# One-hot matrices of two attention sums made by GpSimd instead of VectorE

### What does this kernel compute?

```python
def gatv2_layer(x, Wl, Wr, att, bias, src, dst, n_nodes, heads, ch, concat):
    xl = (x @ Wl).reshape(n_nodes, heads, ch)
    xr = (x @ Wr).reshape(n_nodes, heads, ch)
    m = xl[src] + xr[dst]
    e = jax.nn.leaky_relu(m, NEG_SLOPE)
    logits = jnp.einsum('ehc,hc->eh', e, att)
    mx = jax.ops.segment_max(logits, dst, num_segments=n_nodes)
    ex = jnp.exp(logits - mx[dst])
    denom = jax.ops.segment_sum(ex, dst, num_segments=n_nodes)
    alpha = ex / denom[dst]
    out = jax.ops.segment_sum(alpha[:, :, None] * xl[src], dst, num_segments=n_nodes)
```

### What does the change do?

Where all four tiles of a group are read back (the first two layers), GpSimd makes the one-hots, with one tensor-scalar instruction for each tile, and VectorE none. With 1 head the instruction is the one that VectorE ran; with 4 heads one instruction of VectorE on a group becomes four of GpSimd. The buffers and waits stay. The fourth block's layer, which has K = 2, keeps VectorE.

```diff
--- before.py
+++ after.py
@@ -1334,6 +1334,7 @@
     TS = ex.shape[1] // H
     on_act = {1: 0, 4: 2, 8: 1}[H]
     K = kept.shape[2]
+    by_pool = K == S
     with ExitStack() as es:
         sb = k.alloc(es)
         k.begin()
@@ -1366,8 +1367,8 @@
             eng.wait_ge(reloaded.sem(i), reloaded.at(i))
 
         def pool():
-            if K == S:
-                return
+            if by_pool:
+                return mark_by_pool()
             for i in range(G):
                 if i >= R:
                     gp.wait_ge(summed.sem, summed.at(i - R + 1))
@@ -1389,10 +1390,10 @@
             for i in range(G + 2):
                 if i >= 2:
                     add(i - 2)
-                if i < G:
+                if i < G and not by_pool:
                     mark(i)
-                    if H > 1:
-                        weigh(i)
+                if i < G and H > 1:
+                    weigh(i)
                 if i == 0:
                     vec.memset(acc[:, 0, :], 0.0).then_inc(cleared.sem, cleared.up())
             vec.wait_ge(added.sem, added.at(T))
@@ -1452,14 +1453,22 @@
         def mark(i):
             if i >= 3:
                 vec.wait_ge(summed.sem, summed.at(i - 2))
-            if H == 1:
+            t = S * i
+            onehots(k, oh[:, t % (3 * S):t % (3 * S) + 4, :], dl, t).then_inc(marked.sem, marked.up())
+
+        def mark_by_pool():
+
+            for i in range(G):
+                if i >= 3:
+                    gp.wait_ge(summed.sem, summed.at(i - 2))
                 for t in range(S * i, S * i + S):
-                    ins = vec.tensor_scalar(oh[:, t % (3 * S), :], k.iof[:, :], dl[:, t:t + 1], ex[:, t:t + 1],
-                                            ALU.is_equal, ALU.mult)
-            else:
-                t = S * i
-                ins = onehots(k, oh[:, t % (3 * S):t % (3 * S) + 4, :], dl, t)
-            ins.then_inc(marked.sem, marked.up())
+                    place = oh[:, t % (3 * S), :]
+                    if H == 1:
+                        ins = gp.tensor_scalar(place, k.iof[:, :], dl[:, t:t + 1], ex[:, t:t + 1], ALU.is_equal,
+                                               ALU.mult)
+                    else:
+                        ins = gp.tensor_scalar(place, k.iof[:, :], dl[:, t:t + 1], None, ALU.is_equal)
+                ins.then_inc(marked.sem, marked.up())
 
         def weigh(i):
             wait_rows(vec, i)
```

### Where does the old version spend its time?

The page is one execution under the profiler, slowest core; times in us unless marked ns, Lnnn a source line. Parts: engine busy times, 40 slices in busy tenths (PEclk is TensorE's granted clock), DMA queues, the critical chain, the costliest instruction groups (busy, mean ns, idle before and its releaser), DMA issues. The chain is left out here.

```text
span 8344.7 us, 74634 instructions
## 1 busy us (share of the span) xinstructions
PE 5030.7 (60%) x21298; PEld 3478.2 (42%) x21299; DVE 4141.7 (50%) x8674; ACT 1505.0 (18%) x4674; POOL 3680.9 (44%) x3998
## 2 busy tenths in 40 slices
PE   1267757467765885444666412289973577564796
PEld 0155435345544543333343311168852233243564
DVE  9767679666688523433111491011135444697322
ACT  1021147211111310000111100000011122263110
POOL 0156640266611775663666686710021556373012
PEclk8588879788898897676777655589955555597898
DMA  5056645166654033332332321033421333264212
GB/s 225 20 163 202 201 141 183 58 197 203 200 171 131 7 117 92 92 91 70 88 87 82 48 64 29 10 104 141 139 71 52 97 107 113 75 181 143 64 31 64
DMA packets 490307, 907.92 MB, mean 109 GB/s; under 512 B 119217, under 2 KB 329483, under 8 KB 480067
## 3 DMA queue, kind: packets, MB, share of 16 engines
q1 hardware_dynamic: 344467, 607.93, 21.7%
q0 software_dynamic: 145456, 295.22, 13.7%
HBM read 638.16 MB, written 264.08 MB: 108 GB/s over the span
## 5 line engine op out<-in xcount | busy, mean ns | idle before, releaser
L169 PE MATMUL ps<-g,oh 128*128 128x265 f32 (+3 forms) x3520 | 952.8, 421 | 664.1 <-DVE oh L1234 278.6
L173 POOL DMA_INDIRECT g<-xl_g,src_m x880 | 846.4, 962 | 555.6 <-issue 236.5
L169 PEld LDWEIGHTS ps<-g,oh 128*128 128x128 f32 x3520 | 697.5, 207 | 919.0 <-DVE oh L1234 419.2
L173 POOL DMA_INDIRECT attr<-attr_rows,ids x440 | 450.8, 1025 | 583.6 <-SPq L129 356.5
L169 PE MATMUL ps<-g,ident 128*128 128x256 f32 x1760 | 560.9, 445 | 238.0 <-issue 228.2
L173 POOL DMA_INDIRECT wide<-gat_rows,src_n x536 | 508.2, 948 | 370.2 <-issue 154.4
L169 PE MATMUL ps<-w,hT 128*128 (+2 forms) x1808 | 505.3, 427 | 161.9 <-ACT hT L2809 138.0
L173 POOL DMA_INDIRECT g<-hx_rel,xtyp x440 | 429.6, 976 | 247.6 <-issue 130.3
L169 PEld LDWEIGHTS ps<-g,ident 128*128 128x128 f32 x1760 | 371.6, 223 | 372.5 <-issue 321.8
L180 POOL DMA_INDIRECT pair_counts<-pair_count,pair_spot x416 | 468.3, 1126 | 127.7 <-POOL pair_spot L1677 79.2
L1563 DVE TENSOR_SCALAR ohT<-rowb,pidx 128x512 bf16<-128x512 bf16 x464 | 160.3, 353 | 717.6 <-remote 459.9
(11 more groups left out here) (592 smaller groups left out, 9317.3 us busy)
## 6 DMA issues: line engine op xcount, KB each, us to landing
kept_g<-g SPq DMA_DIRECT2D x220, 512.0 KB
g<-kept_g SPq DMA_DIRECT2D x220, 512.0 KB
C<-pair_counts SPq DMA_DIRECT2D x50, 1600.0 KB
rowb<-dst_rows_m SPq DMA_DIRECT2D x81, 512.0 KB
pair_counts<-zeros SPq DMA_DIRECT2D x25, 1600.0 KB, 38.5
kept_h<-gk SPq DMA_DIRECT2D x110, 264.0 KB
g<-kept_h SPq DMA_DIRECT2D x110, 264.0 KB
hx_rel<-tb SPq DMA_DIRECT2D x200, 128.0 KB
```

The source lines that it names most:

```text
L169: return k.nc.tensor.matmul(out, lhsT, rhs, start=start, stop=stop, skip_group_check=True)
L173: return k.nc.gpsimd.indirect_dma_start(out=out, out_offset=None, in_=table, in_offset=bass.IndirectOffsetOnAxis(ap=index, axis=0), oob_is ...
```

### How long did it take before?

| | |
|---|---|
| time, median of 3 runs | 8350.51 us (8341.99 to 8353.67) |
| the profiled execution's own time | 8345.97 us |
| its span | 8344.7 us, 74634 instructions |
| VectorE (DVE) busy | 4141.7 us (50%) |
| GpSimd (POOL) busy | 3680.9 us (44%) |
| TensorE (PE) busy | 5030.7 us (60%) |
| ScalarE (ACT) busy | 1505.0 us (18%) |

### What did the forecast say?

VectorE was taken to bound both stretches; once relieved, ScalarE would bound the first and TensorE the second. Savings of 40 and 52 us gave 8350 - 92 = 8258 us, range 8215 to 8375.

### What happened to the run time?

The edit hardly moved the run time (+0.24%).

The changed kernel takes 8368.3 us (median of 15 runs, 8360.2 to 8374.3), the kernel before it 8350.1 us (15 runs beside them): a ratio of 1.0024, 95% interval 1.0016 to 1.0032, so 13 to 27 us slower. The profiled execution has a span of 8364.5 us, against 8344.7 us.

The account below looks back on a forecast made before the run.

Parts of the forecast that it names:

- The step that failed: GpSimd one-hots in both layers: 300 to 450 ns a tile, 1.2 to 1.8 us a group, against 3.0 and 2.7 us.
- one price for both layers: GpSimd's one-hot instruction, two scalar operands to fetch: the same 300 to 450 ns a tile for first and second layer.
- The first layer was put at -40 us: Attention sums of the 4-head layer: 40 us shorter, of about 43 us possible before ScalarE holds the stretch.
- the second at -52 us: Attention sums of the 1-head layer: 52 us shorter, about 47 us before TensorE holds it, and shorter waits for one-hots.
- The break-even: GpSimd's one-hots in both stretches: the move neither gains nor loses near 0.7 us a tile.
- Its strongest rival: GpSimd tensor-scalar of 0.9 us bounds both stretches, 396 us each, 8514 us in all; slower side given 0.21.
- the engine that set both stretches: VectorE, fullest engine before the change, sets the pace: busy 295.4 of 329 us in the first, 269.9 of 300 in the second.
- VectorE's own time: VectorE's busy time after losing the one-hots: about 220 us in the first stretch, 120 us in the second.
- Stretches between fences: Attention sums of the first two layers: each stands between fences, so what it loses the end of the kernel gains.
- the rows read back from DRAM: Kept rows in both stretches must arrive at about 230 to 250 GB/s instead of 176 and 193; may keep part of the gain.
- The clash with the weighing: GpSimd's one-hots lose some time where VectorE's weighing reads SBUF at the same time; no size given, slack called enough.

### Why the prediction failed: the price of GpSimd's instruction

**The cause.** The attention sums of the two layers, two stretches between fences, are set, once VectorE is relieved, by GpSimd's time for the four one-hots of a group. With one operation (4-head layer) that is 4 x 600 ns and on average some 230 ns more where VectorE weighs rows at the same time, 2.63 us a group ((1468.4 - 1179.8) / 439 x 4); VectorE had needed about 3.0 us (326.7 / 110) there, so the 4-head layer became 27 us shorter (326.7 to 300.0 us). With two operations (1-head layer) it is 4 x 798 ns, less small overlaps, 3.11 us a group, against 2.7 us before (300.1 / 110), so the 1-head layer became 46 us longer (300.1 to 346.0 us). The sum is +19 us, and the kernel went from 8350.1 to 8368.3 us. The proof for the second layer: with the multiplication left out, the same layer with everything else in place takes 261.9 us at 611 ns an instruction. The proof for the first: with a multiplication by 1.0 added to each one-hot (705 instead of 600 ns) and nothing else changed there, the stretch grew from 300 to 347 us, and 440 x 105 ns are 46 us.

**The step that failed** was the estimate of 300 to 450 ns for a GpSimd tensor-scalar on 128x128, worked out from an affine select of that size (285 ns) and two iotas (0.82 ns an element). Measured: 600 ns with one operation and 798 with two. The nearest rows by size were of other instructions: neither the affine select (`ident<-ident`) nor the iotas (`tiles<-`, `iof<-`) read a scalar for each partition, as the one-hot does. Taking 64 columns off the two-operation form saved 231 ns, 3.6 ns an element and not 0.82, and some 336 of its 798 ns do not go with the elements. The second mistake was one price for both layers. The first layer's instruction compares, the second's compares and multiplies by a second per-partition operand, which costs 198 ns more, of which 105 come with a second operation whose operand is a constant.

**What the failed step cost the sum.** The first layer was put at -40 us and gave -27, the second at -52 us and gave +46. The misses, 13 and 98 us, are the 110 us between 8258 and 8368 us to within a microsecond. The measured time still lies inside the range, 8215 to 8375 us, but only because the range reached past the time of before: the forecast was a faster kernel, at a chance of 0.74, and it became slower.

**The break-even was right, and was the warning.** The prediction put the price at which GpSimd gains nothing near 0.7 us a tile; by layer it is 0.74 us in the first (326.7 / 440) and 0.68 in the second (300.1 / 440). The measured instruction lies on either side: 0.60 and 0.80. Its strongest rival, GpSimd at 0.9 us a tile as the bound of both stretches (8514 us), had the mechanism and too high a price; it holds in the second layer at 0.80 us. That the one-hot breaks even at 0.7 us, and that no row showed its form, called for more than 0.21 on the slower side: the ceiling of 450 ns was 150 ns too low for one layer and 350 for the other.

**What held.** VectorE was the engine that set both stretches, and the instructions taken from it did lie on the path: with GpSimd's instruction at 600 to 611 ns the layers come down to 267 us (4 heads, VectorE's product of rows and weights cut to 8 of 512 columns) and 262 us (1 head, the multiplication left out). VectorE's own time was foreseen well in the first layer, 220 us against 228 measured; in the second it fell to 163 us and not to 120, as the one-hots taken from it had overlapped (four of 343 ns in 1.11 us), still below TensorE's 223 us. Stretches between fences do pass their change to the end: -27 and +46 us of stretch are +19 us, and the whole kernel took 18 us more.

The prediction also asked whether the rows read back from DRAM would arrive fast enough, at 230 to 250 GB/s. Its own stretches need less in the first layer: 58 MB (176 GB/s x 329 us) in 287 us are 202 GB/s, and in 248 us 233 for the second. The two fastest stretches reached 217 GB/s (4 heads) and 221 (1 head), so the first rate was met and the second is untested.

**The clash with the weighing**, VectorE's product of two of a group's four tiles with their weights, was foreseen without a size. In the 4-head layer a one-hot that begins while VectorE's product of two SBUF operands runs takes 824 ns in the median instead of 600; one that runs already when the product begins keeps its 600, and VectorE's product keeps its median of 685. With the product cut to 8 of 512 columns, no one-hot took longer than 637 ns and the stretch fell from 300 to 267 us, of which about 6 us belong to an earlier start. The Trainium skill, "SBUF — State Buffer", section "Who interferes with whom", says that a VectorE instruction with two SBUF inputs contends with a GpSimd instruction that reads SBUF, and that one with at most one SBUF input outside the two-port modes does not. By that rule only the weighing should lengthen GpSimd's one-hots, and VectorE's adds, which read one operand from PSUM, should not; the trace agrees on both, 824 ns for those begun beside a weighing and 599 beside adds alone.

**On the rate of GpSimd.** The Trainium skill, "GPSIMD Engine Reference", section "4.1 Engine selection", in its row on elementwise add, mul and max, calls GpSimd's one-input operations roughly line-rate. The trace does not bear that out for this instruction: 798 ns on GpSimd against 343 ns on VectorE for the same two-operation one-hot, and the measurement decides.

### What carries over to other kernels?

Before moving work to an engine that idles, divide the stretch by the number of instructions to be moved: that is the price at which the move stops paying, here 0.74 and 0.68 us, and if no row shows the exact form (operation, number of operations, per-partition operands) on the new engine, the spread of the estimate has to cover that price. A change that covers two layers is two changes where the instruction differs; here the one-operation half gained 25 to 27 us and the two-operation half lost 44 to 46.

### What did the runs show of the hardware that was not expected?

On GpSimd a 128x128 f32 tensor-scalar took 600 ns with one operation, 705 with a second one by a constant, and 798 with a second per-partition operand; on 128x64 the last form took 567 ns.

A one-hot pays for the clash only when it starts second: 104 GpSimd one-hots begun during a VectorE product of two SBUF operands took 824 ns in the median, 107 that were running when one began 599, and those 107 products took 685 in the median, as in the kernel before.

In the changed kernel GpSimd's third one-hot of the first layer took 6.84 us instead of 0.60, and TensorE's first matmul came 13.7 us after the start of the stretch instead of 8.1. The lines of the start, in the timeline:

```profile
1181.34 6.84 POOL L1470 TENSOR_SCALAR oh<-iof,dl_m 128x128 f32<-128x128 f32 x1
1181.61 5.58 DVE L1398 MEMSET acc<- 128x6625 f32 x1 [1.33 <-issue]
1187.10 0.63 DVE L1477 TENSOR_TENSOR g<-g,L 128x512 f32<-128x512 f32 x1
...
1188.97 6.77 PE L169 MATMUL ps<-g,oh 128*128 128x265 f32 x16 [19.81 <-POOL oh L1470]
```

The stalled instruction spans VectorE's clearing of the accumulator (L1398, 5.58 us) and ends 0.5 us after the product behind it (L1477). With the first layer alone changed, it is the gather ahead of the first one-hot that spans the clearing, in 7.04 us, and the one-hots take at most 1.09. The stall does not come from the change: with the change undone a gather took 7.05 us across the same clearing, and in the kernel before one took 7.15 us in the fourth block's layer. Nor does the clearing alone make it. In the second layer of the changed kernel, where an add that reads PSUM comes behind it, one-hots beside the clearing took 782 to 794 ns; in the first layer with the product cut to 8 columns they took 590 to 599. In all the traces an instruction across this clearing is stalled only where a product or comparison of 512 columns from two SBUF operands stands next on VectorE. How such an instruction could hold GpSimd before it starts was not settled; the stall is worth some 6 us at most.
